# A prefetch hint for the back branches of five loops in an attention and mixture-of-experts layer

## The chip, the cores and the metric

The kernel runs on one core of one Trainium2 chip. The metric is the device time of one execution in microseconds (us), as the median of several runs. A core has five engines, each with a sequencer and an instruction stream of its own: TensorE (PE, with its weight load PEld), VectorE (DVE), ScalarE (ACT), GpSimd (POOL) and SyncE (SP). They wait for one another by semaphores only.

## The reference

What is computed, cut to what matters (4096 tokens of width 256 in 16 sequences of 256):

```python
xn = _layernorm(x, axis=-1)
s = _L0_attn_ref(xn, L0_attn_w_qkv, L0_attn_w_o)      # 16 heads of 128, window of 64
g = _silu(_L0_ffn_ref(xn, ...))                       # 16 experts, 2 per token, and one shared
x = x + s * g
...
qkv = jnp.einsum('bnd,ed->bne', x, w_qkv)
q, k = _rope(q, k, offset=0)
scores = jnp.einsum('bhnd,bhkd->bhnk', q, k) * scale
scores = jnp.where(valid[None, None], scores, -jnp.inf)
att = jax.nn.softmax(scores, axis=-1)
out = jnp.einsum('bhnk,bhkd->bhnd', att, v)
y = jnp.einsum('bni,di->bnd', out, w_o)
```

## The kernel before

The kernel has four stages. The first normalises x and computes the router's logits, the second the shared expert and the table of which token goes where, the third the experts (a loop over tiles of slots), the fourth the attention and the final product. The attention stage starts at about 330 us and goes to the end. It is the only one that the change touches.

The attention stage handles 512 tokens (two sequences) at a time: NG = 8 such groups. A group has U = 32 units, one for each of 16 heads and 2 sequences. In a unit PE computes the scores of the next unit (L1294, L1295), transposes this unit's softmax (L1349), projects the previous unit's output (L1105, tiles `wo` and `ao`), projects q or k of a later head (L1105, tiles `wqkv` and `x_cur` or `x_next`), multiplies by the values (L1372, L1373) and projects values. For the same unit ACT copies and exponentiates (L745, L716, L749, and L706, L707 for the rotation), DVE finds the row maximum (L1013), multiplies by the cosine (L1005), normalises (L1019, L1022) and takes low halves (L1061), and POOL does the rotation's other half (L499, L504). At the start of each group DVE also finishes the group before: `result` (L1045, L1049) gates its output and adds x.

Everything is written out by hand. Each engine runs its own stream in the written order, and PE's sequencer runs ahead of its matmuls as far as the waits let it. Nothing is planned at run time.

Each engine has a loop over the groups. Its body is 32 units written out in full, and it closes with a register addition and a compare-and-branch back to the body's head. The loops don't cover the same groups, and their bodies don't begin at the same unit:

- PE: `pe.Fori(0, NG - 1)`, L1388, 7 passes. A pass goes from unit 1 of a group to unit 0 of the next.
- ACT: `act.Fori(1, NG - 1)`, L766, 6 passes, from unit 0 to unit 31. Group 0 is written out ahead of the loop.
- DVE: `dve.Fori(1, NG - 1)`, L1091, 6 passes, from unit 2 of a group to unit 1 of the next.
- POOL: `pool.Fori(0, NG - 1)`, L526, 7 passes. SP: `sp.Fori(0, NG - 1)`, L425, 7 passes, with a body of a few DMA issues and waits.

The last group follows each loop as code of its own. So ACT and DVE come into their first pass straight on, without a jump, and all five engines leave their last pass straight on. At the turn from group 0 to group 1 only PE, POOL and SP branch back; at the turns to groups 2 to 6 all five do; at the turn to group 7 none does.

Of the kernel before, what the change touches and what calls it, by code (L numbers as in the profile page):

```python
# [37 lines left out]
NG = TOK // GT  # L38
# [80 lines left out]
def build(nc, x, consts_keep, consts_route, small, we, wqkv, wv, wo, out):  # L119
# [8 lines left out]
    with ctx:  # L128
# [185 lines left out]
        def _(sp):  # L314
# [92 lines left out]
            def turn(it, more):  # L407
                sp.wait_ge(s["d_ofree"], it * 2 + 2)
                sp.dma_start(m["gate"][:, :, :], group_rows(shared_rows, it)).then_inc(s["sh_in"], 16)
                if more:  # L410
                    wait_apart(sp, s["d_proj"], it * U + 4, s["sp_carrier"])
                    sp.wait_ge(s["d_v"], it * H + GJ)
                    sp.dma_start(m["x_next_raw"][:, :, :], xT_groups[bass.ds(it + 1, 1)].squeeze(0)).then_inc(s["xx_in"], 16)
                if more:
                    wait_apart(sp, s["d_proj"], it * U + 4 + 28, s["sp_carrier"])
                    sp.wait_ge(s["d_v"], it * H + GJ + 12)
                    sp.dma_start(m["x_cur_raw"][:, :, :], xT_groups[bass.ds(it + 1, 1)].squeeze(0)).then_inc(s["xc_in"], 16)
                sp.wait_ge(s["d_gate"], it + 1)
                sp.dma_start(m["g1"][:, :, :], group_rows(x, it)).then_inc(s["xr_in"], 16)
                for b in range(1 if more else 2):  # L420
                    sp.wait_ge(s["d_out"], it * 2 + (2 if more else b + 1))
                    rows = slice(0, GJ) if more else slice(2 * b, 2 * b + 2)
                    sp.dma_start(group_rows(out, it)[:, rows, :], m["g2"][:, rows, :]).then_inc(s["out_st"], 16)

            with sp.Fori(0, NG - 1) as it:  # L425
                turn(it, True)
            turn(NG - 1, False)
            sp.wait_ge(s["out_st"], 16 * (NG + 2))
# [3 lines left out]
        def _(pool):  # L432
# [78 lines left out]
            def group(it, more):  # L511
                for u in range(U):
                    if more or u + 3 < U:
                        rope(it * U + u + 3, (u + 3) % 2)
                        rope_sum((u + 3) % 2, ((u + 3) // 2) % 2)
                    if u == FETCH - 1 - early(more):
                        pool.wait_ge(s["w_lo"], W_ALL)
                        wait_apart(pool, s["out_st"], it * 16 + 16, s["pool_carrier"])
                        nc.gpsimd.tensor_copy(m["pos_cur"][:, :, :], m["pos_i"][:, :, bass.ds(it * GJ, GJ)]).then_inc(s["d_cur"], 1)
                        wait_apart(pool, s["d_cur"], it + 1, s["pool_carrier"])  # L520
                    if 0 <= u - FETCH + early(more) < 2 * GJ:
                        k, j = divmod(u - FETCH + early(more), GJ)
                        nc.gpsimd.indirect_dma_start(out=(m["g1"], m["g2"])[k][:, j, :], out_offset=None, in_=slot_rows[:, :],
                                                     in_offset=bass.IndirectOffsetOnAxis(ap=m["pos_cur"][:, k, j:j + 1], axis=0)).then_inc(s["d_g"], 16)

            with pool.Fori(0, NG - 1) as it:  # L526
                group(it, True)
            group(NG - 1, False)

# [2 lines left out]
        def _(act):  # L532
# [208 lines left out]
            def group(it, more):  # L741
                for u in range(U):
                    g, h = it * U + u, u // 2
                    act.wait_ge(s["d_t"], g + 1)
                    nc.scalar.copy(m["pT"][u % 2][:, :], bank[3][:, 0:384]).then_inc(s["d_te"], 1)  # L745
                    if more or u + 1 < U:
                        exps(g + 1, (u + 1) % 2)
                    act.wait_ge(s["d_pv"], g + 1)
                    nc.scalar.copy(m["ao"][u % 2][:, 0, :], bank[4][:, 0:SEQ]).then_inc(s["d_ahi"], 1)  # L749
                    if more or u + 4 < U:  # L750
                        swap_halves(g + 4, u % 2)
                    if u % 2 and (more or h + GJ < H):
                        v_out(it * H + GJ + h, (u // 8 + 1) % 2, h % 4)
                    for name, sem, at in (("x_next", "xx", 8), ("x_cur", "xc", U - 2)):
                        if more and u == at:
                            act.wait_ge(s[sem + "_in"], 16 * it + 32)
                            nc.scalar.copy(m[name][:, 0:DC, :], m[name + "_raw"][:, :, :]).then_inc(s[sem + "_hi"], 1)
                    if isinstance(it, int) and it == 0 and u in V_OUT_UNIT:
                        weights_hi(V_OUT_FIRST + V_OUT_UNIT.index(u))
                    if u + early(more) in (GATE - 3, GATE - 2):  # L760
                        act.wait_ge(s["d_y"], it * 2 * GJ + 2 * GJ)
                        rows = slice(0, 2) if u + early(more) == GATE - 3 else slice(2, 4)
                        nc.scalar.activation(m["g1"][:, rows, :], m["gate"][:, rows, :], ACT.Tanh, scale=0.5).then_inc(s["d_tanh"], 1)

            group(0, True)
            with act.Fori(1, NG - 1) as it:  # L766
                group(it, True)
            group(NG - 1, False)

# [2 lines left out]
        def _(dve):  # L772
# [315 lines left out]

            units(0, 0, U, True)
            units(1, 0, 2, True)  # L1090
            with dve.Fori(1, NG - 1) as it:  # L1091
                units(it, 2, U, True)
                units(it + 1, 0, 2, True)
            units(NG - 1, 2, U, False)
# [4 lines left out]
        def _(pe):  # L1099
# [131 lines left out]
            def experts(t, n):  # L1231

                _, values = nc.values_load_multi_w_load_instructions(
                    m["eid_i"][0:1, bass.ds(t, n)], engines=[mybir.EngineType.PE], min_val=0, max_val=E - 1,
                    skip_runtime_bounds_check_because="stage B bounds the table's values by E - 1, and none is below 0")
                return values
# [148 lines left out]


            units(0, 0, 1, True)
            with pe.Fori(0, NG - 1) as it:  # L1388
                units(it, 1, U, True)
                units(it + 1, 0, 1, True)  # L1390
            units(NG - 1, 1, U, False)
# [61 lines left out]
```

## Time and profile before

| what | value |
|---|---|
| median of 3 runs | 1461.09 us (1461.09, 1461.59, 1458.22) |
| span of the profiled execution, first to last instruction | 1458.0 us |
| PE busy | 1337.6 us, 92% |
| DVE, ACT, POOL busy | 1019.4, 1007.1, 891.0 us |
| mean granted TensorE clock | 0.977 of full speed |

The profile shows one execution. The page gives its span and no other time of it; the fastest run shown is 0.2 us above this span and the median 3.1 us above it. Branch, register and wait instructions have records with a start and a duration, but they don't count as busy. An engine's idle time before an instruction is given with what ended it; "issue" means that no semaphore event explains it.

### The profile page before, as it was taken

Reading aid. Unit: us, or ns where it says so; the run is one execution under the profiler, and the core shown is the slowest. Engines: PE = TensorE matmul, PEld = TensorE weight load, DVE = VectorE, ACT = ScalarE, POOL = GpSimd, SP = SyncE. Lnnn points to the kernel's source line nnn. Section 1 sums busy time; section 2 is a strip of 40 time slices with the busy share of each in tenths; the row PEclk is TensorE's granted clock in tenths of the full one; section 3 lists DMA queues with packets and bytes.
Section 4 is the critical chain, followed back from the end, with each engine's and each line's share of the span. In section 5 each row is a group of like instructions: output and inputs, shape, how many; then the busy total and the mean of one; then the engine's idle time right before and its main releaser. Section 6 shows DMA issues by size and latency. Waiting matters only on the chain.

```text
span 1458.0 us, 27848 instructions
## 1 busy us (share of the span) xinstructions
PE 1337.6 (92%) x8206; PEld 1182.0 (81%) x8208; DVE 1019.4 (70%) x3022; ACT 1007.1 (69%) x2697; POOL 891.0 (61%) x743
## 2 busy tenths in 40 slices
PE   4777787889999999999999999999899989999997
PEld 2466787787898889788988988888789878988996
DVE  7789555557777777666766776667667767777676
ACT  4644565578777677767767776777677767777775
POOL 1656645426765585558655765676567657766864
PEclk9988989999999999999999999999999999999999
DMA  9632555562100110010011001100200010001000
GB/s 317 215 94 95 156 169 171 158 156 72 52 8 30 45 30 1 31 45 30 1 31 48 26 1 42 41 23 1 75 12 19 16 61 16 16 15 48 27 1 30
DMA packets 55751, 88.32 MB, mean 61 GB/s; under 512 B 5680, under 2 KB 40624, under 8 KB 55600
## 3 DMA queue, kind: packets, MB, share of 16 engines
q1 hardware_dynamic: 45232, 61.30, 12.8%
q0 software_dynamic: 6912, 18.88, 5.2%
q10 hardware_dynamic: 3456, 6.29, 1.3%
q8 instruction: 74, 1.21, 0.3%
q14 instruction: 77, 0.63, 0.1%
HBM read 59.19 MB, written 27.26 MB: 59 GB/s over the span
## 4 chain that ended last, share of the span: by engine, by line
PE 74%; DVE 9%; issue 7%; ACT 5%; POOL 3%; DMA 1%; SPq 0%; POOLq 0%; ACTq 0%; DVEq 0%
PE bank L1105 50%; PE bank L1372 6%; PE bank L1349 5%; PE bank L1295 5%; PE bank L1294 4%; PE bank L1373 4%; DVE oht L926 1%; DVE ohp L925 1%; POOL rot L499 1%; POOL qk L504 1%; DMA xg<-in_x 1%; PE bank L1244 1%; ACT rot L707 1%; DVE xT L843 1%; DMA xs<-xn_rows,slot_cur 1%
## 5 line engine op out<-in xcount | busy, mean ns | idle before, releaser
L499 POOL TENSOR_TENSOR rot<-rot,keep 128x512 f32<-128x512 f32 x256 | 338.0, 1320 | 325.3 <-ACT rot L707 325.2
L504 POOL TENSOR_TENSOR qk<-qcos,rot 128x512 f32<-128x512 f32 x256 | 328.6, 1284 | 73.1 <-DVE qcos L1005 38.8
L1105 PE MATMUL bank<-x_cur,wqkv_hi 128*128 128x512 f32 x896 | 301.4, 418 | 0.0
L1022 DVE TENSOR_SCALAR p<-p,rsum 128x128 f32<-128x128 f32 (+1 forms) x512 | 285.1, 596 | 9.0
L1013 DVE CUSTOM_DVE_ANT_0 p<-bank,keep 128x128 f32<-128x128 f32 (+1 forms) x512 | 145.3, 321 | 179.2 <-issue 165.5
L1105 PE MATMUL bank<-wo_hi,ao 128*128 128x256 f32 x1024 | 246.9, 304 | 1.3 <-DVE ao L1061 0.9
L716 ACT ACTIVATE p<-p,nmax 128x128 f32<-128x128 f32 (+1 forms) x512 | 216.2, 426 | 22.5 <-DVE nmax L1013 22.2
L706 ACT COPY rot<-bank 64x512 f32<-64x512 f32 x256 | 149.2, 583 | 83.7 <-PE bank L1105 81.7
L749 ACT CAST ao<-bank 128x256 fp32r<-128x256 f32 x256 | 95.4, 373 | 121.2 <-PE bank L1373 116.2
L1005 DVE TENSOR_TENSOR qcos<-bank,keep 128x512 f32<-128x512 f32 x256 | 175.4, 685 | 4.6 <-ACT rot L707 4.5
L1105 PEld LDWEIGHTS bank<-wo_hi,ao 128*128 128x128 f32 x1024 | 176.9, 190 | 2.0 <-DVE ao L1061 1.1
L1105 PE MATMUL bank<-x_cur,wqkv_lo 128*128 128x512 f32 x448 | 176.7, 394 | 0.0
L745 ACT COPY pT<-bank 128x384 f32<-128x384 f32 x256 | 123.0, 481 | 68.0 <-PE bank L1349 59.0
L1105 PE MATMUL bank<-wv_hi,x_cur 128*128 128x512 f32 x384 | 151.6, 395 | 0.0
L707 ACT COPY rot<-bank 64x512 f32<-64x512 f32 x256 | 147.8, 577 | 3.1
L1105 PE MATMUL bank<-wo_lo,ao 128*128 128x256 f32 x512 | 144.8, 283 | 0.0
L1105 PEld LDWEIGHTS bank<-x_cur,wqkv_hi 128*128 128x128 f32 x896 | 137.9, 192 | 0.1
L1019 DVE RECIPROCAL rsum<-psum 128x2 f32<-128x2 f32 x256 | 42.5, 166 | 135.4 <-ACT p L716 135.4
L1372 PE MATMUL bank<-pT,v 128*128 128x192 f32 x512 | 128.1, 332 | 7.5 <-ACT pT L745 7.4
L1294 PEld LDWEIGHTS bank<-qk 128*128 128x128 f32 x512 | 94.6, 188 | 48.9 <-POOL qk L504 17.1
L1349 PE MATMUL bank<-keep,p 128*128 128x128 f32 x768 | 126.7, 274 | 2.6 <-DVE p L1022 2.5
L1295 PE MATMUL bank<-qk 128*128 128x192 f32 x512 | 126.2, 328 | 0.0
(179 smaller groups left out, 2943.6 us busy)
## 6 DMA issues: line engine op xcount, KB each, us to landing
slot_rows<-yc SPq DMA_DIRECT2D x80, 128.0 KB
ffn_stage<-in_we ACTq DMA_DIRECT2D x24, 256.0 KB, 3.7
qkv_stage<-in_wqkv SPq DMA_DIRECT2D x18, 256.0 KB, 3.2
xg<-in_x SPq DMA_DIRECT2D x8, 512.0 KB, 9.5
xn_rows<-xn SPq DMA_DIRECT2D x8, 512.0 KB, 5.5
xT_groups<-xT_raw SPq DMA_DIRECT2D x8, 512.0 KB, 4.2
shared_rows<-ysh SPq DMA_DIRECT2D x8, 512.0 KB, 4.2
x_next_raw<-xT_groups SPq DMA_DIRECT2D x8, 512.0 KB, 5.7
```

Of the source, the lines that this page charges most:

```text
L499: nc.gpsimd.tensor_tensor(rot, rot, sin, ALU.mult).then_inc(s["d_sin"], 1)
L504: nc.gpsimd.tensor_tensor(m["qk"][head_par][par][:, :], m["qcos"][par][:, :], m["rot"][par][:, :], ALU.add).then_inc(s["d_rope"], 1)
L706: nc.scalar.copy(m["rot"][b][0:64, :], bank[b][64:128, :])
L707: nc.scalar.copy(m["rot"][b][64:128, :], bank[b][0:64, :]).then_inc(s["d_qs"], 1)
L716: last = nc.scalar.activation(m["p"][par][:, cols], m["p"][par][:, cols], ACT.Exp, bias=m["nmax"][par][:, k:k + 1], scale=-1.0, accum_out= ...
L1005: tt(m["qcos"][par][:, :].rearrange("p (b n) -> p b n", b=2), bank[par][:, :].rearrange("p (b n) -> p b n", b=2), cos, ALU.mult).then_inc( ...
L1022: last = ts(m["p"][par][:, cols], m["p"][par][:, cols], m["rsum"][par][:, k:k + 1], None, ALU.mult)
L1105: last = mm(dst, w[a], v[b], start=start and i == 0, stop=stop and i == 2, skip_group_check=shared_bank)
L1294: mm(bank[2][:, 0:128], q[:, at:at + 128], k[:, at:at + 128], start=True, stop=True)
L1295: mm(bank[2][:, 128:320], q[:, at + 128:at + 256], k[:, at + 64:at + 256], start=True, stop=True).then_inc(s["d_s"], 1)
L1349: last = nc.tensor.transpose(bank[3][:, k * P:(k + 1) * P], m["p"][u % 2][:, k * P:(k + 1) * P], m["ident"])
L1372: mm(bank[4][:, 0:192], v[:, 2 * b, col:col + HD], m["pT"][u % 2][:, 0:192], start=True, stop=False, skip_group_check=True)
```

## The change

In each of the five loops the call that opens it is replaced by the general form with an option that asks for a hint on the back branch. The built program gains one instruction for each engine, a branch prefetch hint as the first instruction of the body. It names the loop's closing branch as likely to be taken. No other instruction is added, removed or moved, and the loops of the earlier stages stay as they are.

```diff
-            with sp.Fori(0, NG - 1) as it:
+            with nc.Fori(0, NG - 1, engines=[sp.engine], hint_back_edge=True) as it:
                 turn(it, True)
...
-            with pool.Fori(0, NG - 1) as it:
+            with nc.Fori(0, NG - 1, engines=[pool.engine], hint_back_edge=True) as it:
                 group(it, True)
...
-            with act.Fori(1, NG - 1) as it:
+            with nc.Fori(1, NG - 1, engines=[act.engine], hint_back_edge=True) as it:
                 group(it, True)
...
-            with dve.Fori(1, NG - 1) as it:
+            with nc.Fori(1, NG - 1, engines=[dve.engine], hint_back_edge=True) as it:
                 units(it, 2, U, True)
                 units(it + 1, 0, 2, True)
...
-            with pe.Fori(0, NG - 1) as it:
+            with nc.Fori(0, NG - 1, engines=[pe.engine], hint_back_edge=True) as it:
                 units(it, 1, U, True)
                 units(it + 1, 0, 1, True)
```

On ACT, this is where the body of the attention loop begins: the values' copy that ends group 0, the entry into the loop, the counter's register operation (ISA) and the first copy of unit 0.

```order
 L711 COPY v<-bank 128x512
 L766 UNCONDITIONAL_BRANCH
+L766 BRANCH_PREFETCH_HINT
 L766 ISA
 L745 COPY pT<-bank 128x384
```

The hint stands ahead of the body's first instruction, a whole pass ahead of the branch that it names. On DVE it stands in the same place, behind `result` of the group before and ahead of the wait for the scores.

```order
 L1049 TENSOR_TENSOR g<-g 128x512
 L1091 UNCONDITIONAL_BRANCH
+L1091 BRANCH_PREFETCH_HINT
 L115 ISA
 L1013 ISA p,nmax<-bank,keep 128x128
```

PE, POOL and SP gain the same row at the heads of their loops.

## Rows read from the trace of the kernel before

**Rows 1.** The page: span, and the chain that ended last by engine.
```profile
span 1458.0 us, 27848 instructions
...
PE 74%; DVE 9%; issue 7%; ACT 5%; POOL 3%; DMA 1%; SPq 0%; POOLq 0%; ACTq 0%; DVEq 0%
```

**Rows 2.** Waits of PE from 350 us: what ended them; us in total, times, longest.
```profile
PE bank L1294 <- POOL qk L504: 12.5, 9, 2.0
PE bank L1294 <- issue: 9.9, 6, 2.0
PE bank L1372 <- ACT pT L745: 6.1, 7, 1.3
```

**Rows 3.** The five closing branches by line: duration ns min/median/max, first and last start.
```profile
L1388 PEldq COMPARE_BRANCH  x7: 83/3363/3757, 475.2 to 1322.3; - x7
...
L766 ACTq COMPARE_BRANCH  x6: 40/45/50, 611.4 to 1320.6; - x6
...
L1091 DVEq COMPARE_BRANCH  x6: 60/68/69, 625.2 to 1331.2; - x6
...
L526 POOLq COMPARE_BRANCH  x7: 44/50/53, 471.7 to 1318.6; - x7
...
L425 SPq COMPARE_BRANCH  x7: 40/45/45, 486.4 to 1332.8; - x7
```

**Rows 4.** PE in order of time: scores at the heads of groups; start, us, instruction.
```profile
468.84 0.38 PE L1294 MATMUL bank<-qk 128*128 128x128 f32 x2
...
606.82 0.38 PE L1294 MATMUL bank<-qk 128*128 128x128 f32 x2
...
635.33 0.38 PE L1294 MATMUL bank<-qk 128*128 128x128 f32 x2
...
749.48 0.38 PE L1294 MATMUL bank<-qk 128*128 128x128 f32 x2
...
1316.09 0.38 PE L1294 MATMUL bank<-qk 128*128 128x128 f32 x2
...
1339.10 0.38 PE L1294 MATMUL bank<-qk 128*128 128x128 f32 x2
```

**Rows 5.** In order of time around one back branch of ACT, PE and DVE; [idle before].
```profile
756.67 0.48 ACT L745 COPY pT<-bank 128x384 f32<-128x384 f32 x1 [1.61 <-issue]
...
757.29 0.40 PE L1372 MATMUL bank<-pT,v 128*128 128x192 f32 x1 [1.08 <-ACT pT L745]
...
761.49 0.37 PE L1294 MATMUL bank<-qk 128*128 128x128 f32 x1 [2.01 <-issue]
...
770.90 0.29 DVE L1013 CUSTOM_DVE_ANT_0 p<-bank,keep 128x128 f32<-128x128 f32 x1 [2.56 <-issue]
...
773.47 0.38 PE L1294 MATMUL bank<-qk 128*128 128x128 f32 x1 [1.73 <-POOL qk L504]
```

**Rows 6.** Instruction DMA in one group, 749.48 to 891.94 us: packets, MB, share.
```profile
q8 instruction: 9, 0.15, 0.5%
q14 instruction: 10, 0.08, 0.2%
```

**Rows 7.** First five units of groups 2 and 4: length, busy times, clock, DMA.
```profile
606.82:635.33 28.51, 23.50 (x131) 20.21 (x130) 17.53 (x51) 16.29 (x44) 13.33 (x10) 0.94 0.24 77
...
891.94:918.65 26.71, 21.95 (x131) 18.75 (x130) 17.68 (x52) 16.34 (x44) 13.52 (x10) 1.00 0.25 82
```

**Rows 8.** DVE's last operation of `result`, at a taken turn and at the last.
```profile
759.69 0.69 DVE L1049 TENSOR_TENSOR g<-g 128x512 f32<-128x512 f32 x1
...
1325.53 1.81 DVE L1049 TENSOR_TENSOR g<-g 128x512 f32<-128x512 f32 x1
```

**Rows 9.** PE after its first back branch, where ACT and DVE don't branch.
```profile
478.86 0.37 PE L1294 MATMUL bank<-qk 128*128 128x128 f32 x1 [1.13 <-issue]
```

**Rows 10.** Instruction DMA after the loops: 1336.5 to 1337.5 and 1373 to 1375 us.
```profile
q8 instruction: 1, 0.02, 6.3%
...
q14 instruction: 2, 0.02, 3.5%
```

## The prediction

> **What bounds the kernel now.** I read the page first: PE carries 74% of the chain that ended last, and "issue", time that no semaphore explains, 7% [rows 1]. The change touches only the attention stage, so the next view is PE's waits in that stage. The reader is to see that PE hardly waits there at all: three causes hold 28.5 us of idle time in 1100, in 22 waits of at most 2 us [rows 2]. Six of them, 9.9 us, end by "issue" ahead of the scores, and the attention loop has six taken back branches. So I looked at the branches themselves. PE's closing branch takes 83 ns the one time that it falls through and about 3.4 us the six times that it jumps; those of ACT, DVE, POOL and SP never take more than 69 ns [rows 3]. That short record doesn't clear them, since an engine can stand still behind its branch. In order of time around one turn, ACT's first copy of the new pass comes after 1.61 us of idle "issue" time and PE's product with the values waits 1.08 us for it; PE's own jump then leaves 2.01 us; DVE's first operation of its new pass comes after 2.56 us of "issue", and PE's next scores wait 1.73 us for the rotated q and k behind it [rows 5]. Three engines lose a fetch after their jump, one after another, and PE pays for each of them. POOL and SP show nothing of this kind.
>
> That these are fetches of instructions is shown by the DMA view: in one group of 142 us, 9 packets of 16 KB and 10 of 8 KB of instructions come in [rows 6]. The bodies are fetched anew in every pass.
>
> **What a turn costs, from the stage itself.** The trace holds its own comparison, because at the turn to group 7 no engine branches back, at the turn to group 1 only PE does (of the three that lose time), and at the five turns between all three do. I measure a group from its first scores to those of the next [rows 4]:
>
> - Groups 2 to 6, all three jump: 1316.09 − 606.82 = 709.27 us for five, 141.85 each.
> - Group 1, PE alone jumps: 606.82 − 468.84 = 137.98 us.
> - A group whose turn has no jump: its first five units as group 7 has them, 1339.10 − 1316.09 = 23.01 us, and its other 27 units as group 2 has them, 749.48 − 635.33 = 114.15 us (4.23 each). Together 137.16 us.
>
> Five undisturbed units would be 5 × 4.23 = 21.1 us, so 1.9 us of a turn are left without any jump. That is DVE: it has `result` of the group before to do in these units, and at the last turn the add in it took 1.81 us where it took 0.69 at a turn with jumps [rows 8]. I leave this in the sum, as it should now appear at every turn.
>
> **The change part by part.** *What it removes.* If the block at the body's head is there when the engine jumps, each of the five groups goes from 141.85 to 137.16 us: 5 × 4.69 = 23.5 us. Group 1 goes from 137.98 to 137.16: 0.8 us. Together 24.3 us. This counts the clock too: in group 2 the first five units ran at 0.94 of the clock and in group 4 at 1.00, 28.51 against 26.71 us [rows 7]; the dip follows the idle stretches, and group 7's turn has none. That DVE's and ACT's fetches matter more than PE's long branch is the point to see here: PE's jump alone, 3.4 us in its record, left 1.13 us of idle PE [rows 9] and cost its group 0.8 us, since the sequencer was ahead of the matmuls.
>
> *What it adds.* One hint on each engine per pass. The trace of before has no such instruction. The nearest rows are the short branches, about 50 ns [rows 3]; 7 passes would be 0.35 us on one engine. Below, it is nothing, where the engine waits for a semaphore next, as ACT, DVE and POOL do, or where PE's sequencer is ahead. I take 0.
>
> *What may come back at the exits.* After the last pass the engines fall through, and a hint that says "taken" is then wrong. Each engine seems to bring in one block at a time: behind the loops a single packet of PE's size comes 14 to 15 us after PE's exit (which is at 1322.3 [rows 3]), and two of the small size come between 1373 and 1375 [rows 10], 42 us or more behind the exits of DVE (1331.2) and ACT (1320.6) [rows 3]. If a hint turns this one fetch towards the loop's head, then the block behind the loop is missing, and the engine stands still once at the end of the block in which it left, at about these times. Bounds: nothing, if the fetch is made up in time after the fall-through, for which there are 14 us and more; or one stall on each engine at the price of a back edge, 1.13 us for PE alone [rows 9], 1.61 for ACT and 2.56 for DVE [rows 5], 5.3 us in all. ACT's and DVE's blocks end within 2 us of each other, so their stalls would overlap. I take PE's and DVE's, 1.13 + 2.56 = 3.7 us. POOL's and SP's exits I put at nothing: POOL idles in every unit waiting for ACT, and SP only stores.
>
> *Sum.* 24.3 − 3.7 = 20.6 us off. Against the profiled execution's span of 1458.0 us [rows 1] this makes 1437.4; the median of the runs is 3.1 us above that span, so 1461.1 − 20.6 = 1440.5 us. What a measurement of this kernel can tell from no change is about 0.3%, 4.4 us.
>
> **Rivals.** *The hint does nothing.* The rows show fetches that follow the order of the code and, at a jump, one that starts only with the jump; none shows a fetch directed ahead of a jump, since no hint was there. Then all is as before: 1461 us. Against it speaks only that the long time from hint to branch, a whole pass of 142 us, leaves any prefetch ample time. The Trainium skill (Runtime: NRT & Kernel Launch, "Instruction fetch mechanics") says that "Prefetch is purely sequential" and that a taken branch out of the two resident blocks has to fetch before it goes on. The second half is what the 3.4 us of PE's branch show [rows 3]; by the first half alone a hint would change nothing and the time would be 1461 us.
>
> *It works on some engines only.* If PE alone is freed, its share is what PE alone costs in group 1, 0.8 us in each of six turns, or at most the 2.01 us of idle time that it leaves when ACT is late as well [rows 5]: 5 to 12 us, 1449 to 1456. If PE stays as it is and ACT and DVE are freed, groups 2 to 6 become like group 1: 5 × (141.85 − 137.98) = 19.4 us, less 2.6 at the exit, 1444 us.
>
> *The gain is eaten at the turn.* Without the stalls DVE's work at the turn meets POOL's, as at the last turn [rows 8]. If its add grows by another 1.1 us at each of six turns, 6.7 us come back: 1447. For it: this row nearly tripled at the one turn without jumps. Against it: group 7 already contains this case and is what I computed from. I count it to the forecast's own range.
>
> *Slower.* The hint could act where it stands, at the head, rather than near the branch. It would then spend the one fetch on a block that is already there, the second block of the body would be missing, and each engine would stall at the first block's end in every pass, with the back edges as slow as before. The price per pass is that of the exits above, 3.7 us, for 6 passes of ACT and DVE and 7 of PE: 6 × 3.7 + 1.1 = 23 us, 1484. It is decided by whether the fetch is turned at the hint or at the block that holds the branch. Nothing in the rows speaks for it; I leave it a small chance.
>
> **How the numbers follow.** The forecast (all three engines freed): 0.70. Its own range is 1436 us (24.3 off and nothing at the exits, rounded down) to 1449 (5.3 at the exits and 6.7 of DVE). Nothing happens: 0.13. Some engines only: 0.12, 1444 to 1456. Slower: 0.05. The range 1434 to 1456 leaves out "nothing" and "slower", 0.18, and little else. Faster by over 0.3%, below 1456.7: 0.70 + 0.12 = 0.82; same 0.13; slower 0.05.
>
> **What would show each step.** PE's closing branch would fall from 3.4 us to some 0.1 to 0.3 us. The "issue" waits ahead of PE's scores and of DVE's L1013 at the body's head, and of ACT's L745, would be gone at the turns to groups 2 to 6. Groups 1 to 6 would each be 137 to 138 us from scores to scores, with the granted clock at 1.00 in their first five units. Instruction packets per group would be no more than 9 and 10, and probably fewer, as what is turned to a resident block need not come in. After the loops PE would show one "issue" wait at about 14 us behind its exit, and ACT or DVE one at about 1374 us less what was gained; if these are missing, 3.7 us more are gained. I am wrong if the branch still takes 3 us (the hint is not followed), if it is short and ACT and DVE still stand still behind theirs (some engines only), or if new "issue" waits appear inside the pass, away from its two ends (slower).

## The result and the profile after

The median went from 1459.65 us (4 runs, the three of before and a fourth, 1451.90 to 1461.59) to 1436.27 us (4 runs, 1427.89 to 1439.38), a ratio of 0.9847 with a 95% interval of 0.9802 to 0.9892. That is 23.4 us where 20.6 were forecast. The profiled execution has a span of 1434.3 us.

The page after, its span, instruction queues and chain; [rows 1] has the span and the chain of before:

```profile
span 1434.3 us, 27881 instructions
...
q8 instruction: 20, 0.33, 0.1%
q14 instruction: 27, 0.22, 0.0%
...
PE 73%; DVE 11%; issue 6%; ACT 5%; POOL 2%; DMA 2%; SPq 0%; POOLq 0%; DVEq 0%; ACTq 0%
```

In one group of before alone there were 9 and 10 packets of instructions [rows 6], and in its groups 2 to 6 (606.82 to 1316.09 us):

```profile
q8 instruction: 45, 0.74, 0.4%
q14 instruction: 50, 0.41, 0.2%
```

Now the whole kernel has 20 and 27, and the window from the first scores of group 2 to those of group 7 has none at all. The DMA queues of that window, 604.59 to 1289.67 us:

```profile
## 3 DMA queue, kind: packets, MB, share of 16 engines
q1 hardware_dynamic: 9360, 13.11, 5.8%
q0 software_dynamic: 1920, 5.25, 2.6%
```

The branches and the hints of PE and DVE by line (duration in ns, lowest, median, highest), to be set beside [rows 3]:

```profile
L1388 PEldq BRANCH_PREFETCH_HINT  x7: 31/31/50, 336.6 to 1159.1; - x7
L1388 PEldq COMPARE_BRANCH  x7: 88/228/244, 473.8 to 1295.9; - x7
...
L1091 DVEq BRANCH_PREFETCH_HINT  x6: 39/39/56, 482.9 to 1167.8; - x6
L1091 DVEq COMPARE_BRANCH  x6: 55/61/84, 618.6 to 1303.7; - x6
```

PE's branch fell from 3.4 to 0.23 us, and a hint costs 31 to 56 ns. The waits of PE from 350 us, beside [rows 2]:

```profile
PE bank L1294 <- POOL qk L504: 6.3, 6, 3.9
PE bank L1349 <- DVE p L1022: 2.3, 5, 0.8
PE bank L1105 <- DVE g L1045: 1.5, 4, 0.4
```

The six "issue" waits are gone. What is new is that one of the waits for POOL is 3.9 us long, where none was above 2.0. The groups, from scores to scores (length, busy times, clock, DMA): group 1, groups 2 to 6 together, and the last with the tail.

```profile
467.42:604.59 137.17, 136.33 (x834) 121.59 (x832) 100.17 (x305) 102.44 (x277) 91.40 (x73) 1.00 0.09 27
604.59:1289.67 685.08, 681.11 (x4162) 607.89 (x4161) 501.49 (x1517) 512.25 (x1381) 458.47 (x365) 1.00 0.08 27
1289.67:1434.32 144.65, 133.43 (x813) 118.33 (x811) 101.03 (x307) 98.35 (x270) 86.96 (x69) 0.99 0.09 27
```

Groups 2 to 6 take 137.02 us each, where they took 141.85 [rows 4], and group 1 takes 137.17. From the first scores of group 1 to those of group 7, 847.25 us became 822.25: 25.0 gained. From there to the end 141.95 us (1458.04 − 1316.09) became 144.65: 2.7 lost. The attention stage as a whole went from 1128.3 to 1106.0 us (its first scores are at 329.70 and 328.28). The other 1.4 us of the difference of the spans lie ahead of the stage, where nothing was changed. Among the kernels below, the stage's start lies anywhere from 322.9 to 331.0 us. So I compare the stage by its profile, and take the times for the ratio.

The 2.7 us are these two operations, POOL's last rotation and PE's scores behind it:

```profile
1416.28 1.26 POOL L499 TENSOR_TENSOR rot<-rot,keep 128x512 f32<-128x512 f32 x1 [3.57 <-issue]
...
1419.00 0.38 PE L1294 MATMUL bank<-qk 128*128 128x128 f32 x1 [3.92 <-POOL qk L504]
```

POOL stood still 3.57 us ahead of this rotation, which starts 124 us behind its loop's exit (1292.1). About 1 us of that is the usual wait for ACT, 1.07 us in the unit before. POOL's record of that wait ends at 1413.7, and the rotation follows 2.6 us later where it otherwise follows after 0.13. I read these 2.6 us as a fetch, from two 8 KB packets that come in between 1414 and 1417.5 us, where the kernel before has one (1439 to 1443). PE waited for POOL, and soon after, from 1419.85 us, its granted clock was 0.50 for 3.35 us (1.2 GHz, the lower of its two levels). Dips of this kind stood at three turns of before, those to groups 2, 3 and 5 (0.94 in the first five units), and now at none. The row is the window 1419.85 to 1423.20 us:

```profile
1419.85:1423.20 3.35, 3.35 (x17) 3.35 (x16) 1.37 (x8) 1.68 (x6) 0.00 (x0) 0.50 0.00 0
```

### The profile page after: what moved, and what is told of

It is laid out like the page before. It is cut to its first block, busy times and chain, and to the rows that moved or that the text cites. A ratio compares the mean times of both kernels' runs of the same rounds, so it can differ in the third digit from the quotient of the medians.

```text
span 1434.3 us, 27881 instructions
## 1 busy us (share of the span) xinstructions
PE 1334.5 (93%) x8206; PEld 1179.6 (82%) x8208; DVE 1030.4 (72%) x3022; ACT 1006.2 (70%) x2697; POOL 893.1 (62%) x743
## 3 DMA queue, kind: packets, MB, share of 16 engines
q10 hardware_dynamic: 3456, 6.29, 1.3%
## 4 chain that ended last, share of the span: by engine, by line
PE 73%; DVE 11%; issue 6%; ACT 5%; POOL 2%; DMA 2%; SPq 0%; POOLq 0%; DVEq 0%; ACTq 0%
PE bank L1105 48%; PE bank L1372 5%; PE bank L1349 5%; PE bank L1295 5%; PE bank L1294 4%; PE bank L1373 4%; DVE oht L926 2%; DVE ohp L925 2%; ACT p L716 1%; POOL qk L504 1%; POOL rot L499 1%; DMA xg<-in_x 1%; ACT rot L707 1%; PE bank L1244 1%; ACT rot L706 1%
## 5 line engine op out<-in xcount | busy, mean ns | idle before, releaser
L1022 DVE TENSOR_SCALAR p<-p,rsum 128x128 f32<-128x128 f32 (+1 forms) x512 | 289.1, 604 | 9.0
L1105 PEld LDWEIGHTS bank<-x_cur,wqkv_hi 128*128 128x128 f32 x896 | 137.2, 191 | 0.0
```

Of the source, the lines that this page charges most:

```text
L1022: last = ts(m["p"][par][:, cols], m["p"][par][:, cols], m["rsum"][par][:, k:k + 1], None, ALU.mult)
L1105: last = mm(dst, w[a], v[b], start=start and i == 0, stop=stop and i == 2, skip_group_check=shared_bank)
```

## The experiments

The table gathers what each kernel's profile shows of the attention stage: the mean of groups 2 to 6 in us from scores to scores, the last group with the tail, and the ratio of the times to those of before with its interval (a dash for kernels that ran once).

```
kernel                       groups 2-6  last+tail  ratio
before                       141.85      141.95     1
hints on all five            137.02      144.65     0.9847 (0.9802 to 0.9892)
e1  PE, ACT, DVE             137.22      141.77     0.9827 (0.9792 to 0.9861)
e2  PE                       139.89      142.02     0.9891 (0.9841 to 0.9941)
e3  ACT, DVE                 137.17      141.77     0.9797 (0.9753 to 0.9841)
e4  POOL, SP                 141.77      145.14     1.0046 (1.0021 to 1.0070)
e5  filler, no hint          142.31      141.52     0.9991 (0.9962 to 1.0019)
e6  long PE body, hint       137.21      141.78     0.9808 (0.9765 to 0.9851)
e7  long PE body, no hint    137.21      141.68     -
e8  e1 and a later add       135.71      146.10     0.9771 (0.9733 to 0.9809)
e9  e8 and later gathers     135.70      140.11     0.9746 (0.9712 to 0.9779)
e10 ACT                      139.79      141.69     -
e11 DVE                      139.01      141.96     -
```

The theory after the result was: the gain comes from three fetches, one each on PE, ACT and DVE, and the hint on POOL, which had nothing to save, costs one stall at the exit. The first rival was that PE's long branch is the cost and the others come along with it; the second that the wait at the end comes from the exits of PE, ACT or DVE.

**e1: hints on PE, ACT and DVE only.**

```diff
-            with nc.Fori(0, NG - 1, engines=[sp.engine], hint_back_edge=True) as it:
+            with sp.Fori(0, NG - 1) as it:
...
-            with nc.Fori(0, NG - 1, engines=[pool.engine], hint_back_edge=True) as it:
+            with pool.Fori(0, NG - 1) as it:
```

> Hints on PE, ACT and DVE alone; POOL's and SP's loops are as before. Theory: the gain is made by these three hints, and the wait of 3.9 us on PE near the end of the changed kernel comes from POOL's hint. Then groups 1 to 6 are 137.2 us each as in the changed kernel, POOL's last rotation loses its 3.57 us of idle issue time, and the time is about 3.3 us below that of the changed kernel: 1433 us, 0.982 of before. Rival: the wait at the end comes from the exits of PE, ACT or DVE; then it stays, and the time is 1436 us as with all five hints.

The median is 1432.81 us. The groups stay at 137.2 us, and the last one loses its 2.9 us. POOL's last rotation in order of time waits for ACT's data alone, 1.12 us, and one packet comes in around it (1413 to 1417.5 us), as before the change:

```profile
1413.33 1.28 POOL L499 TENSOR_TENSOR rot<-rot,keep 128x512 f32<-128x512 f32 x1 [1.12 <-ACT rot L707]
```

So the wait was that of POOL's or SP's hint, and the exits of PE, ACT and DVE cost nothing that the groups show.

**e4: hints on POOL and SP only**, the other half of e1.

```diff
-            with sp.Fori(0, NG - 1) as it:
+            with nc.Fori(0, NG - 1, engines=[sp.engine], hint_back_edge=True) as it:
...
-            with pool.Fori(0, NG - 1) as it:
+            with nc.Fori(0, NG - 1, engines=[pool.engine], hint_back_edge=True) as it:
```

> Hints on POOL and SP alone, the two loops that show no fetch at their back branch. Theory: nothing is gained in the groups (141.85 us each for 2 to 6), and POOL stands still once near the end for some 3.5 us, which costs PE about 3.3 us: 1463 us, 1.002 of before. Rival, the end's wait comes from the other engines' exits: no wait there, and the time is that of before, ratio 1.000.

The ratio is 1.0046, 1.0021 to 1.0070, that is 3 to 10 us; the last group shows 3.2 of them (145.14 against 141.95). The same operation of POOL stands still as with five hints:

```profile
1439.25 1.26 POOL L499 TENSOR_TENSOR rot<-rot,keep 128x512 f32<-128x512 f32 x1 [3.78 <-issue]
```

The idle time is POOL's own; SP's hint alone was not tried.

**e2: a hint on PE alone.** The edit is the last hunk of the change by itself.

> A hint on PE alone. Theory: ACT and DVE hold the turn, since PE's sequencer is ahead of its matmuls; PE's branch becomes about 0.2 us, yet groups 2 to 6 only go from 141.85 to between 139.8 and 141.0 us, and group 1, where PE alone jumps, to 137.2. Time 1449 to 1456 us, 0.992 to 0.997 of before. Rival: PE's branch of 3.4 us is the cost, because it is the only record that is long; then groups 2 to 6 fall by 3 us and more, to 138.5 or less, and the time is 1441 us or less.

PE's branch is short (216 ns in the median), and groups 2 to 6 are 139.89 us in the mean, as the theory had it. PE's "issue" waits are gone here; its waits for POOL (13.9 us) and ACT (6.1 us) stay. The median, 1442.19 us, is below the 1449 to 1456 that I expected. The ratio, 0.9891, has an interval up to 0.9941, which still reaches into the expected 0.992 to 0.997. The attention stage gained 10.4 us (1117.9 against 1128.3); of the 1457.53 us of before that this run was set against, that is a ratio of 0.993. In this profile the stage starts at 323.3 us, 6.4 earlier than in before, ahead of anything that was changed.

This run and e3 also tell whose packets are whose: with PE's hint alone the larger ones fall from 74 to 20 and the smaller ones stay at 77, with ACT's and DVE's hints alone it is 74 and 27. So the 16 KB packets are PE's, and the 50 of 8 KB that went are ACT's and DVE's.

**e3: hints on ACT and DVE alone**, the third and fourth hunk of the change.

> Hints on ACT and DVE, none on PE, POOL and SP. Theory: every turn becomes like the one to group 1 of before, where PE alone jumps: PE's branch still takes 3.4 us, but groups 1 to 6 are 138.0 us each. 19.4 us are gained, 1441 us, 0.987 of before. Rival, PE's branch is the cost: groups 2 to 6 stay at 141 us or more, time above 1455 us.

The median is 1430.65 us and the groups are 137.17 us, as short as with PE's hint on top, though PE's branch is as long as ever:

```profile
L1388 PEldq COMPARE_BRANCH  x7: 83/3617/3892, 473.0 to 1297.2; - x7
```

My 138.0 us were wrong: they let PE's stall keep the price that it has in group 1 of before. The four units of one turn show where it went. First the kernel with hints on ACT and DVE, then the one with all five (length of each unit first):

```profile
741.91:746.21 4.30, 4.30 (x28) 3.73 (x26) 3.51 (x11) 3.79 (x10) 2.73 (x2) 1.00 0.40 122
746.21:752.08 5.87, 4.39 (x28) 3.63 (x26) 5.40 (x13) 4.11 (x11) 3.67 (x3) 1.00 0.01 3
752.08:756.41 4.33, 4.33 (x27) 3.92 (x28) 3.89 (x11) 2.24 (x7) 1.75 (x2) 1.00 0.01 4
756.41:760.63 4.22, 4.22 (x28) 3.81 (x27) 3.69 (x11) 3.44 (x10) 2.76 (x2) 1.00 0.49 139
```

```profile
741.15:745.44 4.29, 4.29 (x27) 3.73 (x26) 3.50 (x11) 3.80 (x10) 2.73 (x2) 1.00 0.37 122
745.44:749.66 4.22, 4.22 (x27) 3.81 (x26) 3.79 (x11) 3.44 (x10) 2.82 (x2) 1.00 0.00 0
749.66:754.08 4.42, 4.42 (x27) 3.84 (x26) 3.95 (x10) 2.35 (x8) 1.84 (x2) 1.00 0.00 0
754.08:759.79 5.71, 4.88 (x27) 3.61 (x25) 5.24 (x13) 4.03 (x12) 3.31 (x3) 1.00 0.27 86
```

Either the second unit is 5.9 us long or the fourth is 5.7. While PE stands still in the second unit, DVE does the work that otherwise holds up the fourth (its busy time is 5.40 of 5.87 us there). In groups 2 to 6 PE's stall thus falls together with DVE's surplus, and PE's hint buys nothing there, although PE still shows six "issue" waits, 8.8 us in all. At the turn to group 1 both are paid: the second unit is 6.15 us, the fourth 5.18, and the group 138.46, where it is 137.31 with PE's hint too (e1). Why they don't overlap at that turn was not looked into.

**e10 and e11: ACT alone, DVE alone**, one hunk each.

> A hint on ACT alone: PE's and DVE's stalls stay. Theory: stalls at a turn hide one another, so that none has a price of its own. With ACT on time PE's stall is partly hidden by its lead: second unit 5.6 to 6.1 us (7.1 to 7.8 before), fourth unit 5.2 to 6.5 as before. Groups 2 to 6 are 139.5 to 140.5 us. Rival, prices add up (all three hints 4.7 us per group, PE alone 2.0 and ACT with DVE 4.7 measured, so ACT and DVE 1.3 to 2.4 each): 139.5 to 140.5 as well, but with the second unit above 6.2.

> A hint on DVE alone: PE's and ACT's stalls stay. Theory: second unit 7.1 to 7.8 us as before, while DVE makes up its extra work in it, so that the fourth unit falls to 4.2 to 4.4 us; groups 2 to 6 are 139.0 to 140.5 us. Rival: DVE's stall is the smallest price, fourth unit above 5.2 us, groups 141 us.

With ACT alone the groups are 139.79 us and their second unit 5.53 to 6.01; with DVE alone 139.01, the second unit 7.12 to 7.57 and the fourth 4.22. Only the fourth unit with ACT alone, 6.29 to 6.61, goes a little beyond the 6.5 that I expected. In gains per group, ACT is worth 2.06 us, DVE 2.84 and both 4.68, so these two nearly add up; PE alone is worth 1.96, and nothing (−0.05) on top of the two.

**e5: one instruction at each head, but no hint.**

```diff
-                units(it, 1, U, True)
+                pe.sem_inc(s["route_in"], 1); units(it, 1, U, True)
```

and likewise on the other four (two on DVE, where the first is carried by an instruction that is there already).

> No hints. Instead each of the five bodies gets one semaphore increment at its head, that nobody waits for, so every later instruction stands one place further on, as with the hint. Theory: the hint acts by what it says of the branch; this kernel is like the one before, PE's branch at 3.3 to 3.8 us, groups 2 to 6 at 141.9 us, ratio 1.000. Rival: the one place moves the bodies to where they fit better; then the groups fall to 137 to 138 us and the ratio is 0.984 as with the hints.

The ratio is 0.9991, 0.9962 to 1.0019, PE's branch takes 3.34 us in the median, and 74 and 78 packets of instructions come in, as in the kernel before (74 and 77). The gain is the hint's, not that of the place of the code.

**e6 and e7: what a hint does when the head is gone.** In the changed kernel nothing is fetched inside the loops, so it can't be told whether a hint fetches the head or only keeps the block behind the loop from taking its place. So PE's body was made twice as long, once with PE's hint (shown) and once without; ACT and DVE have theirs in both, POOL and SP none.

```diff
-                    elif not isinstance(it, int):
+                    elif not isinstance(it, int) or it > 0:
                         project_out(it - 1, U - 1)
...
-            with nc.Fori(0, NG - 1, engines=[pe.engine], hint_back_edge=True) as it:
-                units(it, 1, U, True)
-                units(it + 1, 0, 1, True)
+            with nc.Fori(0, NG // 2 - 1, engines=[pe.engine], hint_back_edge=True) as it:
+                for k in range(2):
+                    units(it * 2 + k, 1, U, True)
+                    units(it * 2 + k + 1, 0, 1, True)
+            units(NG - 2, 1, U, True)
+            units(NG - 1, 0, 1, True)
             units(NG - 1, 1, U, False)
```

> Hints on PE, ACT and DVE, and PE's body covers two groups, so that it jumps back 2 times and not 6 (the rest of its groups is written out). Its body has some 3,500 instructions, twice that of before. Theory A: a hint only keeps the head's block where it is, since the block behind the loop is not fetched over it; a head that has been overwritten in a long body has to be fetched at the jump, PE's branch takes about 3.4 us, and PE's instructions come in again, 8 packets and more per group. Theory B: the hint has the head's block fetched ahead of the jump; the packets come in just the same, but the branch takes about 0.25 us. Groups 137.0 to 138.0 us by both, time about 1433 us, 0.983 of before.

> As the run with two groups per pass, but with no hint on PE (ACT and DVE keep theirs). By both theories PE's two jumps take 3.3 to 3.8 us each and PE's packets come in, 8 and more per group; groups 137 to 138 us, since PE's stall at a turn is hidden when ACT and DVE don't stall.

Both bring PE's code in again, 65 and 66 packets in the whole kernel against 20 with the short body and a hint. I show for each the record of one jump, and then, from the DMA view, packets of PE's size around it. With the hint one packet comes between 599 and 601 us, 6 us and more ahead of the branch, and the branch takes 0.39 us:

```profile
L1388 PEldq COMPARE_BRANCH  x1: 385/385/385, 607.0 to 607.0; - x1
```

```profile
q8 instruction: 1, 0.02, 2.7%
```

Without it one comes ahead of the branch too (604 to 611.7 us), but the branch takes 3.54 us, and another comes during that time (612 to 613.5 us):

```profile
L1388 PEldq COMPARE_BRANCH  x1: 3544/3544/3544, 611.7 to 611.7; - x1
```

```profile
q8 instruction: 1, 0.02, 0.8%
...
q8 instruction: 1, 0.02, 4.8%
```

Each kernel has one more packet, 0.7 to 0.8 us behind the end of its branch, which I take for the block after the head. With the hint it comes between 607 and 609 us, without it between 615 and 617:

```profile
q8 instruction: 1, 0.02, 4.4%
```

```profile
q8 instruction: 1, 0.02, 4.3%
```

So of the three packets around the jump the hint saves the one during the branch, and the branch no longer waits. The records don't show which block a packet holds. That the one ahead of the branch now brings the head is inferred: the body of some 3,500 instructions is brought in anew in each pass, and yet its head is at hand. Theory B holds in this sense. The time does not care, 137.21 us per group in both, for the reason of e3.

**e8: what is left at the turn.** The three hints, and the second operation of `result` moved to later units.

```diff
+            def add_x(it, b):
+                rows = slice(2 * b, 2 * b + 2)
                 dve.wait_ge(s["xr_in"], 16 * (it + 1))
...
                     if u < 2 and not first:
                         result(it - 1, u)
+                    if u in ((3, 5) if more else (2, 3)) and not first:
+                        add_x(it - 1, int(u > 2 + more))
...
```

> Hints on PE, ACT and DVE; besides, DVE's second operation of each half of the result (the add of x, about 0.7 to 1.8 us) moves from units 0 and 1 to units 3 and 5 (2 and 3 in the last group). Theory: what is left at a turn without stalls, some 1.7 us (units of 4.5 and 5.6 us instead of 4.23), is DVE with two operations too many in two units; spread out they fit, the units are below 4.6 us, groups 136.0 us or less, 1 us and more per turn: 1426 us, 0.995 of the run with the three hints. Rival: the rest at the turn is PE's or POOL's own (or the add costs its time wherever it stands), groups stay at 137.1 us.

The groups fall to 135.71 us, 1.5 less than in e1, and the fourth unit from 5.6 to 4.2, so what was left at a turn was DVE's surplus. The adds are not only spread, they are shorter at their new places: 0.67 us each, where the two of a turn took about 1.75 and 1.19 in e1. DVE's busy time falls by 1.1 us per group (502.23 to 496.74 us over groups 2 to 6). Which of the two makes the gain, the place or the shorter add, was not separated. But the last group with the tail is 146.10 us, 4.3 more: POOL waits there in unit 3 for the store that the add now holds up, and PE behind it. PE's granted clock is 0.76 over the 14.5 us from 1299.9 on, and two units take 7.2 us each. POOL's first operation after the wait, then PE's scores:

```profile
1304.08 0.19 POOL L519 COPY pos_cur<-pos_i 128x8 int32<-128x8 int32 x1 [4.65 <-issue]
...
1307.27 0.80 PE L1301 MATMUL bank<-qk 128*128 128x128 f32 x2 [2.87 <-POOL qk L504]
```

**e9: the same with POOL's wait and gathers of the last group two units later.**

```diff
-                    if u == FETCH - 1 - early(more):
+                    if u == FETCH - 1 - early(more) // 2:
...
-                    if 0 <= u - FETCH + early(more) < 2 * GJ:
-                        k, j = divmod(u - FETCH + early(more), GJ)
+                    if 0 <= u - FETCH + early(more) // 2 < 2 * GJ:
+                        k, j = divmod(u - FETCH + early(more) // 2, GJ)
```

> As the run with the later add, whose groups 1 to 6 fell to 135.6 us but whose last group lost two units of 7.2 us. There POOL waits in unit 3 for the store that the later add holds up; here POOL's wait and gathers of the last group stand two units later. Theory: the last group's units 5 and 6 are back at 4.3 us, 6 us gained, attention stage 1094 us, time about 1420 us, 0.974 of before. Rival: the wait is for the gathers or for the store's own length and moves along, units of 5 us and more elsewhere in the last group; time as in the run with the later add, 1425 us.

The last group with the tail is 140.11 us, the attention stage 1095.1, and the median 1422.41 us, 0.9746 of before. So the wait was for the store, as the theory had it. This kernel has the lowest median and the shortest stage of the study, 11 us below the changed one's stage.

## Why the prediction came out as it did

*What a turn costs.* The 137.16 us that I put together from the trace of before, with the turn of group 7 for a turn without jumps, are what the changed kernel has: 137.17 in group 1, 137.02 in the mean of the next five. The removed part was forecast at 24.3 us and measured at 25.0. In the stage as a whole 20.6 us were forecast and 22.3 came off, 0.7 more in the groups and 1.0 less lost at the end. The clock's dips at the turns went too, as forecast: it is 1.00 over groups 2 to 6. The reading of DVE's adds [rows 8] held as well: the two of a turn to groups 2 to 6 take 2.4 to 3.0 us together in the changed kernel, where they took 1.4 at the turns with jumps and 3.0 at the last one.

*Three engines, and PE's least.* The order holds: ACT and DVE together gain 4.68 us per group, PE alone 1.96. The sizes in the rival of "some engines only" missed on one side. PE alone was given 5 to 12 us and gained 10.4; ACT with DVE was given 19.4 us over five groups and gained 23.4, since I let PE's stall keep the price that it has in group 1. What a stall costs depended here on what else was late in the same turn.

*The exits.* This is the step that failed. "I take PE's and DVE's" and "POOL's and SP's exits I put at nothing" were the wrong way round. The sum, 3.7 us, was near what the last group lost, 2.7 to 3.2, by luck: it was the wrong engine. POOL stood still for 3.57 us, some 2.5 of them beyond its usual wait, and PE waited 3.92 for it; with three hints only it is gone (e1), with POOL's and SP's alone it is there (e4). That POOL idles in every unit waiting for ACT, the reason given for putting it at nothing, covered 1 us and not the rest. PE, ACT and DVE do fetch late at their exits: 2 packets of PE's size come between 1304 and 1310 us and 4 small ones between 1344 and 1349, where before there were 1 and 2 [rows 10]. But no unit of the last group is longer for it: its fourth, around the first place, is 5.24 us (5.76 before), and those around the second are 4.22. Why they pass unseen was not tried. At PE the block may have come in time, which was the lower bound in the prediction: the first of its two packets is 5.6 us ahead of the second. ACT and DVE are idle for at most 0.8 us at a time between 1341 and 1350. I had priced an engine by how it fares at the back edge, and an engine that never stalls there at nothing; POOL, which never stalls there, was the one that paid. The mechanism of the prediction fits what was seen: a block missing some way behind the loop, at 2.5 us about the price that it had for DVE's back edge, 2.56 [rows 5]. The engine is what it had wrong.

*The rivals.* That the hint does nothing fell with PE's branch of 0.23 us. The Trainium skill's sentence (Runtime: NRT & Kernel Launch, "Instruction fetch mechanics") that prefetch is purely sequential, by which the time would have stayed at 1461 us, doesn't agree with the 1436.27 us measured, nor with e6, where the head is at hand after a branch of 0.39 us. What the Trainium skill says there of a taken branch to a block that is not at hand, that it has to fetch before it goes on, agrees with e7, 3.54 us. That the gain is eaten at the turn did not happen beyond what group 7 had shown. The slower one, a fetch spent at the head, would have shown "issue" waits of PE inside the pass; there are none.

## What to carry to other kernels

Look at the closing branches and at the first instruction behind each. In the kernel before, PE lost its 3.4 us in the branch's own record, but ACT and DVE lost 2.4 to 2.9 us per pass behind branch records of 40 to 69 ns (from the branch's end to the next record of the engine's own sequencer). Hint the loops that show it and no others: on POOL's and SP's loops, which had their heads at hand, the hints gained nothing and cost a stall of POOL behind its exit. When several engines stall at one turn, their prices need not add (ACT's and DVE's nearly did, PE's did not), so take the last turn, where nothing jumps, for what the stage would be without them.

## What the runs showed of the hardware that I had not expected

- A hint not only shortens the jump: with it PE's body, 1,665 matmuls and weight loads per group, stays where it is, and 45 packets of PE's size in five groups became none. The Trainium skill (Runtime: NRT & Kernel Launch, "Instruction fetch mechanics") speaks of a window of two blocks of 256 instructions, in which such a body could not stay; the measurement decides. The 128 KiB, or 2,048 instructions, that the same section gives for PE would hold it: with waits and register operations a pass has some 1,800 records.
- A hint takes 31 to 56 ns on the engines listed, and PE's branch with its fetch 3.3 us and more, some 60 times that.
- Past a hinted loop the stall comes late. POOL stood still for 3.57 us in one kernel and 3.78 in the other, about 1 us of it its usual wait, some 120 us behind the loop and not at its end.
